# Splitting each gathered row of a graph layer over two lanes 64 partitions apart

### What does this kernel compute?

```python
def reference(x, adj, weightr, weightd, bias):      # x (4096, 256), adj (4096, 4096), 0 or 1
    h = jnp.maximum(_layernorm(x, axis=-1), 0.0)
    A = adj + jnp.eye(N, dtype=adj.dtype)
    deg = A.sum(axis=1)
    dinv = jnp.where(deg > 0, jax.lax.rsqrt(deg), 0.0)
    A = A * dinv[:, None] * dinv[None, :]
    R = h[:SIZE_U] @ weightr                        # SIZE_U = 2048
    D = h[SIZE_U:] @ weightd
    out = A @ jnp.concatenate([R, D], axis=0) + bias
    return x + jax.nn.leaky_relu(out, negative_slope=0.01)
```

### What does the change do?

The tables in HBM are cut at column 1920. A first indirect DMA brings x and columns 0 to 1919 to the node's own lane, as before; a second one, with the indices of the other half of the lanes, brings columns 1920 to 4095 to the lane 64 further (or 64 back). VectorE sums the first piece and ScalarE the second. ScalarE's sums are brought to the node's lane by two copies of 64 lanes each, and then added. Of the last tile, the first part goes across, the others stay. GpSimd waits for ScalarE only ahead of the second gather of a slot, but for the last tile.

```diff
-ACT_COLS = 2176
+TAKEN = 1920
+HERE = C + TAKEN
+ACROSS = N - TAKEN
+LOW, HIGH = slice(0, P // 2), slice(P // 2, P)
...
                 pool.wait_ge(fetch_ready, t + 1)
+                here = bass.IndirectOffsetOnAxis(ap=fetch[:, t:t + 1], axis=0)
+                across = bass.IndirectOffsetOnAxis(ap=fetch_across[:, t:t + 1], axis=0)
                 if t < RING:
                     pool.wait_ge(slot_cleared[t], 1)
                 else:
                     pool.wait_ge(dve_taken, t - RING + 1)
+                if t == LAST:
                     pool.wait_ge(act_summed, t - RING + 1)
...
+                            in_offset=across if n == 0 else here, bounds_check=P - 1,
...
+                nc.gpsimd.indirect_dma_start(
+                    out=slots[:, t % RING, start:HERE], out_offset=None, in_=rows_here[:, :], in_offset=here,
+                    bounds_check=last_row, oob_is_err=False).then_inc(got_here[t % RING], 16)
+                if t >= RING:
+                    pool.wait_ge(act_summed, t - RING + 1)
+                nc.gpsimd.indirect_dma_start(
+                    out=slots[:, t % RING, HERE:ROW], out_offset=None, in_=rows_across[:, :], in_offset=across,
+                    bounds_check=last_row, oob_is_err=False).then_inc(got_across[t % RING], 16)
...
             def sum_tile(t):
-                act.wait_ge(got[t % RING], arrived(t))
-                sum_columns(t, 0, ACT_COLS if t < DIRECT[0] else DIRECT_ACT_COLS, t)
+                act.wait_ge(got_across[t % RING], arrived(t))
+                sum_columns(t, TAKEN, N, t)
...
-                nc.vector.tensor_scalar(fetch[:, s], picked[:, s], float(NONE), None,
+                nc.vector.tensor_scalar(fetch[:, s], picked[:, s], float(NONE), None, ALU.add)
+                nc.vector.tensor_scalar(fetch_across[LOW, s], picked[HIGH, s], float(NONE), None, ALU.add)
+                nc.vector.tensor_scalar(fetch_across[HIGH, s], picked[LOW, s], float(NONE), None,
                                         ALU.add).then_inc(fetch_ready, CHUNK)
...
             def take_tile(t):
-                dve.wait_ge(got[t % RING], arrived(t))
+                dve.wait_ge(got_here[t % RING], arrived(t))
                 read = mark(nc.vector.bn_stats(stats[:, t, :], x_rows(t)))
-                sum_columns(t, ACT_COLS, N, t)
+                sum_columns(t, 0, TAKEN, t)
...
+            def bring_across(t0, t1):
+                dve.wait_ge(act_summed, t1)
+                nc.vector.tensor_copy(sum_across[LOW, t0:t1], sum_act[HIGH, t0:t1])
+                step(nc.vector.tensor_copy(sum_across[HIGH, t0:t1], sum_act[LOW, t0:t1]))
...
             def take_degrees(t0, t1):
                 s = slice(t0, t1)
-                dve.wait_ge(act_summed, t1)
-                dve.wait_ge(dve_step, steps[0])
+                bring_across(t0, t1)
                 step(nc.vector.scalar_tensor_tensor(out=degree[:, s], in0=sum_dve[:, s], scalar=1.0,
-                                                    in1=sum_act[:, s], op0=ALU.add, op1=ALU.add))
+                                                    in1=sum_across[:, s], op0=ALU.add, op1=ALU.add))
...
+            def bring_last_across():
+                one = slice(LAST, LAST + 1)
+                dve.wait_ge(act_summed, LAST + 1)
+                dve.wait_ge(dve_step, steps[0])
+                step(nc.vector.tensor_tensor(last_across[:], sum_dve[:, one], sum_act[:, one], ALU.add))
+                nc.vector.tensor_scalar(degree[LOW, one], last_across[HIGH, :], 1.0, None, ALU.add)
+                mark(nc.vector.tensor_scalar(degree[HIGH, one], last_across[LOW, :], 1.0, None, ALU.add))
```

More of the change, by code:

```diff
@@ L39 @@
 LAGGING = 6
-ACT_COLS = 2176
+TAKEN = 1920
+HERE = C + TAKEN
+ACROSS = N - TAKEN
 LAST_PARTS = [(0, 2048), (2048, 3328), (3328, 4096)]
-DIRECT_ACT_COLS = 2176
 LAST_ACT = [1024, 640, 256]
+LOW, HIGH = slice(0, P // 2), slice(P // 2, P)
 DEG_ROW_AT = 2
@@ L66, in build_program @@
     nc = bacc.Bacc("TRN2", target_bir_lowering=False, num_devices=CORES)
-    table = nc.dram_tensor("table", [DIRECT[0] * P, ROW], F32, kind="ExternalInput").ap()
-    direct_rows = nc.dram_tensor("direct_rows", [(LAST - DIRECT[0]) * P, N], F32, kind="ExternalInput").ap()
+    table_here = nc.dram_tensor("table_here", [DIRECT[0] * P, HERE], F32, kind="ExternalInput").ap()
+    table_across = nc.dram_tensor("table_across", [DIRECT[0] * P, ACROSS], F32, kind="ExternalInput").ap()
+    direct_here = nc.dram_tensor("direct_here", [(LAST - DIRECT[0]) * P, TAKEN], F32, kind="ExternalInput").ap()
+    direct_across = nc.dram_tensor("direct_across", [(LAST - DIRECT[0]) * P, ACROSS], F32,
+                                   kind="ExternalInput").ap()
     last_parts = [nc.dram_tensor(f"last{n}", [P, b - a], F32, kind="ExternalInput").ap()
@@ L108, in build_program @@
         fetch = sb("fetch", [P, OTHERS], U32)
+        fetch_across = sb("fetch_across", [P, OTHERS], U32)
         stats = sb("stats", [P, TILES, 6])
@@ L113, in build_program @@
         sum_dve = sb("sum_dve", [P, OTHERS + 2])
+        sum_across = sb("sum_across", [P, OTHERS])
+        last_across = sb("last_across", [P, 1])
         degree = sb("degree", [P, OTHERS])
@@ L142, in build_program @@
         consts_in = sem("consts_in")
-        got = [sem(f"got{s}") for s in range(RING)]
+        got_here = [sem(f"got_here{s}") for s in range(RING)]
+        got_across = [sem(f"got_across{s}") for s in range(RING)]
         got_last = [sem(f"got_last{n}") for n in range(len(LAST_PARTS))]
@@ L251, in _ @@
                             out=slots[:, t % RING, C + a:C + b], out_offset=None, in_=last_parts[n][:, :],
-                            in_offset=at, bounds_check=P - 1, oob_is_err=False).then_inc(got_last[n], 16)
+                            in_offset=across if n == 0 else here, bounds_check=P - 1,
+                            oob_is_err=False).then_inc(got_last[n], 16)
+                    continue
+                if t < DIRECT[0]:
+                    rows_here, rows_across, start = table_here, table_across, 0
+                else:
+                    rows_here, rows_across, start = direct_here, direct_across, C
+                last_row = rows_here.shape[0] - 1
+                nc.gpsimd.indirect_dma_start(
[6 more added lines that the diff above has]
+                    bounds_check=last_row, oob_is_err=False).then_inc(got_across[t % RING], 16)
         @block.scalar
@@ L432, in sum_direct @@
             def sum_direct(t):
-                dve.wait_ge(got[t % RING], arrived(t))
-                sum_columns(t, DIRECT_ACT_COLS, N, t)
+                dve.wait_ge(got_here[t % RING], arrived(t))
+                sum_columns(t, 0, TAKEN, t)
             def add_direct_sums(t):
                 one = slice(t, t + 1)
-                dve.wait_ge(act_summed, t + 1)
-                dve.wait_ge(dve_step, steps[0])
+                bring_across(t, t + 1)
                 step(nc.vector.scalar_tensor_tensor(out=degree[:, one], in0=sum_dve[:, one], scalar=1.0,
-                                                    in1=sum_act[:, one], op0=ALU.add, op1=ALU.add))
+                                                    in1=sum_across[:, one], op0=ALU.add, op1=ALU.add))
             def invert_direct(t):
@@ L577, in _ @@
             scale_direct(2)
-            add_direct_sums(LAST)
+            bring_last_across()
             sum_last(1)
@@ L750 @@
         in_map = {
-            "table": np.concatenate([x[most], adj[most]], axis=1),
-            "direct_rows": adj[late],
+            "table_here": np.concatenate([x[most], adj[most, :TAKEN]], axis=1),
+            "table_across": np.ascontiguousarray(adj[most, TAKEN:]),
+            "direct_here": np.ascontiguousarray(adj[late, :TAKEN]),
+            "direct_across": np.ascontiguousarray(adj[late, TAKEN:]),
             "x_direct": np.ascontiguousarray(x[held].transpose(1, 0, 2)),
```

### Where does the old version spend its time?

One profiled execution on the slowest core, in us unless ns is written; L12 is line 12 of the kernel. 1 busy time (PEld: TensorE's weight loads), 2 busy tenths in 40 slices (PEclk: granted clock), 3 DMA queues, 4 the chain that ended last, 5 costly groups with the idle time before them and its releaser, 6 DMA issues.

```text
span 159.5 us, 1266 instructions; the slowest of 8 cores (154.0 to 159.5 us)
## 1 busy us (share of the span) xinstructions
PE 109.4 (69%) x290; PEld 47.6 (30%) x290; DVE 113.7 (71%) x359; ACT 88.0 (55%) x120; POOL 47.3 (30%) x43
## 2 busy tenths in 40 slices
PE   0003999999903075759999179599999960999440
PEld 0000121121103031315455035254554410477330
DVE  0899978980998384999996337438989617594863
ACT  8993000000867493969985357931968716836530
POOL 8992000770214222217744022022144700000000
PEclk9999999999996559999999858999999998699998
DMA  5999999999999999987999999999999999841003
GB/s 171 253 283 318 306 353 329 330 337 320 347 327 323 345 319 327 358 292 249 268 305 314 306 336 358 332 336 336 345 318 341 344 322 334 282 190 76 7 0 131
DMA packets 6137, 45.74 MB, mean 287 GB/s; under 512 B 2236, under 2 KB 2237, under 8 KB 3063
## 3 DMA queue, kind: packets, MB, share of 16 engines
q0 software_dynamic: 4256, 35.18, 65.7%
q1 hardware_dynamic: 1874, 10.49, 21.1%
HBM read 71.83 MB, written 0.52 MB: 454 GB/s over the span
## 4 chain that ended last, share of the span: by engine, by line
DMA 60%; DVE 13%; ACT 12%; issue 6%; PE 2%; POOL 2%; SPq 2%; POOLq 0%; DVEq 0%
DMA slots<-table,fetch 32%; DMA slots<-last,fetch 14%; DMA adjT<-columns 14%; ACT slots L264 8%; ACT g L285 2%; DVE slots L367 2%; SPq L206 1%; PE z_ps L608 1%; POOL slots L241 1%; DVE own_rows L590 1%; DVE stats L381 1%; DVE g L373 1%; DVE own_rows L593 1%; POOL slots L245 1%; DVE z_sb L526 1%
## 5 line engine op out<-in xcount | busy, mean ns | idle before, releaser
L264 ACT ACTIVATE slots<-slots 128x2176 f32<-128x2176 f32 (+3 forms) x30 | 56.6, 1886 | 47.4 <-DMA slots<-table,fetch 44.9
L608 PE MATMUL z_ps<-adjT,g 128*128 128x512 f32 x96 | 48.5, 650 | 21.2 <-ACT g L285 21.2
L241 POOL DMA_INDIRECT slots<-table,fetch x24 | 28.0, 1166 | 70.4 <-ACT slots L264 33.4
L599 PE MATMUL deg_ps<-adjT,ones 128*1 128x512 f32 x64 | 29.8, 629 | 14.4 <-DMA adjT<-columns 14.4
L367 DVE SCALAR_TENSOR_TENSOR slots<-slots 128x960 f32<-128x960 f32 (+3 forms) x30 | 32.5, 1082 | 1.7 <-DMA slots<-direct_rows,fetch 1.6
L608 PEld LDWEIGHTS z_ps<-adjT,g 128*128 128x128 f32 x96 | 19.1, 208 | 44.7 <-ACT g L285 25.9
L381 DVE BATCH_NORM_STATS2 stats<-slots 128x6 f32<-128x256 f32 x24 | 10.2, 423 | 18.6 <-DMA slots<-table,fetch 18.5
L358 DVE TENSOR_REDUCE most<-adjT 128x4 f32<-128x2048 f32 x7 | 16.0, 2280 | 1.4 <-DMA adjT<-columns 1.3
L599 PEld LDWEIGHTS deg_ps<-adjT,ones 128*1 128x1 f32 x64 | 5.5, 87 | 37.7 <-issue 37.7
L285 ACT ACTIVATE g<-g,c 128x256 f32<-128x256 f32 x24 | 10.8, 498 | 5.1 <-DVE c L409 5.1
L259 ACT ACTIVATE slots<-ones 128x4352 f32<-128x4352 f32 x3 | 11.2, 3813 | 0.0
(11 more groups left out here) (80 smaller groups left out, 104.2 us busy)
## 6 DMA issues: line engine op xcount, KB each, us to landing
adjT<-columns SPq DMA_DIRECT2D x7, 1024.0 KB, 19.0
adjT<-own_columns SPq DMA_DIRECT2D x1, 1024.0 KB, 8.9
xs<-x_own SPq DMA_DIRECT2D x1, 512.0 KB, 3.8
direct<-x_direct SPq DMA_DIRECT2D x1, 512.0 KB, 5.9
w_sb<-weights SPq DMA_DIRECT2D x1, 512.0 KB
out<-own_rows SPq DMA_DIRECT2D x2, 256.0 KB, 2.1
slots<-table,fetch POOLq DMA_INDIRECT x24, 19.3
slots<-direct_rows,fetch POOLq DMA_INDIRECT x3, 21.4
```

What stands on the lines that cost most here:

```text
L241: nc.gpsimd.indirect_dma_start(out=slots[:, t % RING, :], out_offset=None, in_=table[:, :], in_offset=at, bounds_check=DIRECT[0] * P - 1, ...
L264: nc.scalar.activation(cols, cols, ACT.Copy, accum_out=sum_act[:, at:at + 1]).then_inc(act_summed, 1)
L599: ins = pe.matmul(colsum_ps, ones[:, 0:1], adjT[:, t, :], start=(first and t == t0), stop=(last and t == t1 - 1))
L608: ins = pe.matmul(z_ps[:, half, k, :], g[:, t % BUFS, k * P:(k + 1) * P], adjT[:, t, :], start=first, stop=last)
```

### How fast was the old version?

| what | value |
|---|---|
| time, median of 3 runs | 160.62 us (159.19 to 160.76) |
| profiled execution, span of the slowest core (2) | 159.5 us |
| spans of the 8 cores in it | 154.0 to 159.5 us |
| TensorE matmul busy | 109.4 us (69%) |
| VectorE busy | 113.7 us (71%) |
| ScalarE busy | 88.0 us (55%) |
| GpSimd busy | 47.3 us (30%) |
| bytes moved by DMA | 45.74 MB, mean 287 GB/s |
| DMA's share of the chain that ended last | 60% |

### What was predicted before the run?

The prediction took the 16 DMA engines to bound most of the kernel, with an uneven tail. Its sum was 160.6 - 2.9 - 0.5 + 0.4 + 0.8 + 0.3 = 158.7 us; it predicted 158.6 us, range 155.3 to 162.6.

### Faster or slower?

The edit cost 0.83% of the run time.

The changed kernel took 162.07 us (median of 17 runs, 160.05 to 163.36) against 160.52 us for the kernel before (17 runs); the ratio is 1.0083, with a 95% interval of 1.0053 to 1.0113. In a later repeat (experiment 4) it took 161.6 us against 158.19 us, ratio 1.0125 (1.0021 to 1.0229).

The account below looks back on a forecast made before the run.

Parts of the forecast that it names:

- the charge on GpSimd's doubled gathers: At GpSimd, 27 more indirect DMAs of 1.17 us each, mostly off the path: 0.4 us charged for the start.
- Balance, 2.9 us plus 0.5 us: DMA tail behind 136 us: averaging lanes 64 apart saves about 2.9 of 6.5 us, plus 0.5 us of earlier ring stalls.
- Packets, 0.8 us: In the gathers' queue, 4256 packets nearly double, skipped ones included: only 0.8 us charged.
- The copies across, 0.3 us: At the kernel's end, two dependent VectorE operations of some 0.17 us each add 0.3 us.
- The strongest way to the other side: At the DMA engines, each extra packet costs some 30 ns unhidden: 6.5 us, about 164.5 us; slower by over 1% given 0.22.

Follow-up runs that it names:

- experiment 4: The changed kernel run again unaltered on a second chip, against the kernel before: 161.6 us against 158.19 us, ratio 1.0125.

### Why was the prediction wrong?

The forecast was 158.6 us, 1.2% faster (its sum came to 158.7); the kernel took 162.07 us, 0.8% slower, inside the range (155.3 to 162.6 us) but on the other side.

**The step that failed** is the charge on GpSimd's doubled gathers: "mostly off the path", 0.4 us. GpSimd's busy time was forecast rightly (50 to 60%, and it was 50%). What came with them at other engines' semaphores was not thought of, and it cost two cores 5 to 6 us. The sum followed core 2, the slowest before, and for that core it was near: 1.9 us less was forecast, and its span fell by 2.3 us. The time is now set by cores 5 and 7.

**The main cause.** With two gathers per row, semaphore updates come late on one die. In each of the five profiles of such kernels, the word that TensorE has finished the column sums came 6 to 10 us late on two cores; in the profiles of four kernels with one gather per row (32 cores), the update was recorded within 0.1 us. ScalarE waits for that word before it sums the next slot, so on cores 5 and 7 it stood for 7.4 and 5.8 us. The ring of slots ran drier (core 5 moved 266 GB/s from 64 to 84 us in place of 322, core 7 248 in place of 284), and TensorE's last pair of tiles started 6.1 and 6.4 us later. The end was 13.5 and 13.1 us behind the last gathered packet, where the other cores had 10.6 to 11.5. The two cores went from 154.0 and 154.9 us to 159.7 and 160.0. In a repeat (ratio 1.0125) they lost 5.3 and 5.0 us by their medians. With ScalarE's copy of the sums moved one tile later and nothing else changed, they lost 2.0 and 2.5 us, and the kernel took 1.0022 of the kernel before, though the updates stayed 8 to 9 us late (each loss is taken against the kernel before on the same chip, and the two sets of runs are from two chips); the same move in the kernel before gave 0.9989. So the wait at this one copy is about half of their loss. The other half belongs to no single wait that the runs single out.

**Balance, 2.9 us plus 0.5 us.** Right in kind and, as far as it is measured, in size. The last gathered packet of core 2 ended at 146.0 us in place of 148.7. A kernel that splits the rows but keeps both pieces in their own lane ran at 1.0284 of the kernel before (two runs) where the full change, not run beside it, had 1.0083 and 1.0125: 2.5 to 3.2 us for the crossing, with over 1% of uncertainty.

**Packets, 0.8 us.** Too low, by a little. The queue's share of 16 engines' span, times the span, is the gathers' time per engine: on core 2, which moved the same bytes, 0.657 x 159.5 = 104.8 us before and 0.673 x 157.2 = 105.8 us after; on core 3 it went from 104.4 to 107.1 us. Over the eight cores it is 0.8 to 2.7 us for 3888 packets over 16 engines, 3 to 11 ns each. The Trainium skill, "DMA: Bandwidth & Descriptors", section "Why small descriptors are slow (HBM only)", names a fixed overhead of about 3 cycles per packet and some descriptor bytes, which weighs on packets of 256 bytes. The trace agrees that at 8.7 KB it is small.

**The copies across, 0.3 us.** About right, and off the main cause: two steps of 0.15 us each for the last tile.

**What was not in the sum.** The measured time is longer than the slowest core's span by 1.8 us in the kernel before and in all its variants, and by 2.15 us in the changed kernel and in all of its own. These 0.35 us lie outside the profiled span; they are all that is left of the loss once the copy is moved (slowest span 157.3 us in both kernels, 159.42 against 159.07 us).

**The strongest way to the other side** was named as 30 ns for each extra packet, 164.5 us. That is not what happened: the DMA engines kept 325 to 335 GB/s from 84 to 124 us on every core, where they had 323 to 339 before.

**Left open.** Why a semaphore's update is late, and on which cores, is not shown. 27 empty gathers added to the kernel before made it late by 3 to 5 us, which leaves GpSimd's issues and the packets behind them both in question. The strongest rival is the recording itself. On cores 4 to 7 of the changed kernel the trace holds 1476 to 1526 semaphore updates, on the others 1897 to 1899, so records are missing on one die. In all five profiles with two gathers per row, and in the one with empty gathers, both the late column sums and the late small steps of VectorE fell on the die with missing records and never on the other four cores; in the profiles of the kernel before and its variants without extra gathers there was neither. The late column sums were on cores 5 and 7, or, in the two such kernels profiled on one certain chip, on cores 1 and 3. Every run on record comes with spans by core, so no time here is known to be free of recording. Whether a run without it would show the loss at all, no run here can tell. Holding ScalarE's copy by hand in the kernel before cost cores 5 and 7 only 2.9 and 1.5 us, which again leaves 2.4 and 3.5 us of their loss without a cause shown.

### What carries over to other kernels?

Balancing the load of DMA engines is paid in gathers, and in these runs the price of a gather was not only its own time: before doubling them, look for in-order engines that wait for one semaphore while full buffers queue behind it, and try that wait a tile later. Where a wait ends long after its sender did, count the semaphore updates in the trace of each core as well: if some are missing there, the recording is a suspect. Read a change by core: a mean of the cores at rest hid two cores at +5 us, and the time is the slowest core's. And before moving work to mend a wait, see whether TensorE has slack, since a start of its main loop two tiles later made the kernel before 1.7 to 2.6% slower.

### What did the runs show of the hardware?

A semaphore update of TensorE can be recorded, and end ScalarE's wait, 6 to 10 us after the matmul's modelled end, on two cores of one die, in kernels in which GpSimd issues indirect DMAs back to back, one per 1.26 us; in kernels with half as many gathers it took 0.1 us or less. It hit cores 5 and 7 in three profiles and cores 1 and 3 in two, each time the die on which the trace lacks records of semaphore updates, so the recording may have a part in it. An indirect DMA of 16-byte rows whose indices are all out of bounds showed only 32 packets for 128 lanes. Eight matmuls of 128x512 took 3.70 us at a granted clock of 1.00, and 6.62 us at one of 0.55 behind 3.23 us of idleness. And the time outside the span grew by 0.35 us with the program.
